# Routed sums of a macaron block: the expert weights applied on ScalarE, the adds joined by pairs

### What does this kernel compute?

```python
def _L0_ffn_ref(x, ...):                  # x is normalised; 1024 tokens, H = 256, 8 experts
    topk_idx, topk_w = _route(x2d, router_weight, e_score_correction_bias)   # top 2 of 8
    cw = zeros((T, E)).at[arange(T)[:, None], topk_idx].add(topk_w)
    # every expert's MLP, weighted by cw, summed:
    routed = sum(cw[:, e, None] * _mlp(x2d, gate_w[e], up_w[e], down_w[e]) for e in range(E))
    return routed + _mlp(x, shared_gate_w, shared_up_w, shared_down_w)

x = x + 0.5 * _L0_ffn_ref(_layernorm(x), ...)    # first sparse pass
x = x + _L0_attn_ref(_layernorm(x), ...)         # 16 heads, 4 groups, window 128
x = x + 0.5 * _L0_ffn_ref(_layernorm(x), ...)    # second sparse pass, same weights
```

### What does the change do?

For pairs 1 to 3 ScalarE multiplies each 128x256 block of `yab` by its weights in place, and VectorE adds both tiles of a pair in one 128x512 instruction, twice. For pair 0 the first product is still multiplied and added by VectorE, tile by tile; ScalarE weighs only the second, and the pair is loaded in two transfers of one tile each. That is 2 + 3 x 4 = 14 ScalarE instructions behind each pass. Behind the first one, those of pair 3 stand after the normalisation of pairs 0 and 1 and ahead of the split of their transposes.

```diff
@@ SyncE
-                for b in range(PAIRS):
+                for t in range(2):
+                    sp.dma_start(yab[:, 0, t].rearrange("p a h -> p (a h)"), pairs[:, 0, t]).then_inc(s_yt[t], 16)
+                for b in range(1, PAIRS):
                     sp.dma_start(yab[:, b].rearrange("p t a h -> p t (a h)"), pairs[:, b]).then_inc(s_yl[b], 16)
@@ ScalarE
+            def weigh(f, b):
+                if b == 0:
+                    act.wait_ge(s_wts, 2 * f + 2)
+                else:
+                    act.wait_ge(s_yl[b], 16 * (f + 1))
+                for a in range(0 if b else 1, TOPK):
+                    for t in range(2):
+                        if b == 0:
+                            act.wait_ge(s_yt[t], 16 * (f + 1))
+                        i = act.activation(yab[:, b, t, a, :], yab[:, b, t, a, :], ACT.Copy,
+                                           scale=wts[:, 1 - a, 2 * b + t:2 * b + t + 1])
+                    i.then_inc(s_z, 1)
...
+            weigh(0, 0)
+            weigh(0, 1)
             mid_inv_std(0)
+            weigh(0, 2)
             mid_inv_std(1)
             normalise_pair(0)
             normalise_pair(1)
+            weigh(0, 3)
             highs(1, 0)
             mid_inv_std(2)
...
             ffn(1)
+            for b in range(PAIRS):
+                weigh(1, b)
@@ VectorE
-                dve.tensor_reduce(wts[:, 0, ts], v3(kept[f][h], E), AX_X, ALU.add)
+                dve.tensor_reduce(wts[:, 0, ts], v3(kept[f][h], E), AX_X, ALU.add).then_inc(s_wts, 1)
...
             def combine(f, b):
-                dve.wait_ge(s_yl[b], 16 * (f + 1))
-                for a in range(TOPK):
-                    for t in (2 * b, 2 * b + 1):
-                        i = dve.scalar_tensor_tensor(out=x[:, t, :], in0=yab[:, b, t % 2, a, :], scalar=wts[:, 1 - a, t:t + 1],
+
+                xs = x[:, 2 * b:2 * b + 2, :]
+                if b == 0:
+                    for t in range(2):
+                        dve.wait_ge(s_yt[t], 16 * (f + 1))
+                        i = dve.scalar_tensor_tensor(out=x[:, t, :], in0=yab[:, 0, t, 0, :], scalar=wts[:, 1, t:t + 1],
                                                      in1=x[:, t, :], op0=ALU.mult, op1=ALU.add)
-                    if a == 0:
-                        link(i)
-                i.then_inc(s_fin, 1)
+                else:
+                    dve.wait_ge(s_z, 7 * f + 2 * b)
+                    i = dve.tensor_tensor(xs, yab[:, b, :, 0, :], xs, ALU.add)
+                link(i)
+                dve.wait_ge(s_z, 7 * f + 2 * b + 1)
+                dve.tensor_tensor(xs, yab[:, b, :, 1, :], xs, ALU.add).then_inc(s_fin, 1)
```

More of the change, by code:

```diff
@@ L269, in macaron_kernel @@
         s_yl = [sem(f"s_yl{k}") for k in range(TT // 2)]
+        s_yt = [s_yl[0], sem("s_yt")]
+        s_z = sem("s_z")
+        s_wts = sem("s_wts")
         s_fin = sem("s_fin")
```

### What does the profiler show before the change?

The page is one execution under the profiler, slowest core; times in us unless marked ns, Lnnn a source line. Parts: engine busy times, 40 slices in busy tenths (PEclk is TensorE's granted clock), DMA queues, the critical chain, the costliest instruction groups (busy, mean ns, idle before and its releaser), DMA issues.

```text
span 339.4 us, 6957 instructions
## 1 busy us (share of the span) xinstructions
PE 299.4 (88%) x1880; PEld 249.2 (73%) x1880; DVE 265.6 (78%) x736; ACT 205.8 (61%) x626; POOL 176.1 (52%) x251
## 2 busy tenths in 40 slices
PE   8998998999999899799999988778999999999800
PEld 3776967899984488697777876667889789899700
DVE  4988897866767985979889889989888877666636
ACT  2565944477651467979899878674557355666500
POOL 7247732576772057746556545533177326767710
PEclk9989999999999999969999999999999999999955
DMA  6989656244315203444322322920023623432246
GB/s 216 266 206 276 209 144 207 68 128 111 82 70 178 90 13 83 101 96 94 70 65 63 74 60 43 280 58 2 9 102 135 185 84 90 126 97 79 79 153 232
DMA packets 50741, 40.06 MB, mean 118 GB/s; under 512 B 14091, under 2 KB 45583, under 8 KB 50576
## 3 DMA queue, kind: packets, MB, share of 16 engines
q1 hardware_dynamic: 46960, 31.16, 33.8%
q0 software_dynamic: 3744, 8.47, 7.1%
HBM read 21.54 MB, written 13.60 MB: 104 GB/s over the span
## 4 chain that ended last, share of the span: by engine, by line
DVE 23%; PE 22%; POOL 15%; ACT 14%; issue 12%; DMA 11%; SPq 0%; POOLq 0%; DVEq 0%; ACTq 0%
PE psum L985 14%; POOL y_dram L584 9%; ACT prob L888 8%; DMA y_dram<-y,yi 4%; POOL xg_dram L566 3%; POOL yi L578 3%; DVE x L1573 3%; DVE psum L1681 3%; DVE nmax L1684 2%; DMA xg<-xg_dram 2%; DMA yab<-y_dram 2%; ACT pall L907 2%; DVE xa L1371 1%; DMA x<-x_in 1%; DVE bst L1343 1%
## 5 line engine op out<-in xcount | busy, mean ns | idle before, releaser
L584 POOL DMA_INDIRECT y_dram<-y,yi x46 | 48.6, 1058 | 37.3 <-ACT y L757 17.9
L649 POOL TENSOR_SCALAR_AFFINE_SELECT pcur<-pall 128x512 fp32r<-128x512 f32 x64 | 41.3, 649 | 40.3 <-ACT pall L907 29.7
L888 ACT ACTIVATE prob<-psum,nmax 128x128 f32<-128x128 f32 x128 | 45.6, 381 | 8.5 <-DVE nmax L1684 8.2
L566 POOL DMA_INDIRECT xg_dram<-xa,idx x32 | 33.6, 1049 | 30.5 <-DVE idx L1474 21.4
L1088 PE MATMUL psum<-dnw,uh 128*128 x184 | 38.8, 303 | 0.7 <-DVE uh L1567 0.7
L985 PE MATMUL psum<-guh,th 128*128 x92 | 33.6, 366 | 2.9 <-DVE tl L1550 2.8
L1095 PE MATMUL psum<-zeros 128*128 128x512 bf16 x140 | 34.5, 400 | 1.5 <-POOL zeros L520 1.5
L743 ACT ACTIVATE sg<-psum 128x176 f32<-128x176 f32 x46 | 14.6, 318 | 28.7 <-PE psum L985 28.7
L985 PE MATMUL psum<-guh,tl 128*128 x92 | 29.8, 324 | 0.0
L985 PE MATMUL psum<-gul,th 128*128 x92 | 29.6, 322 | 0.0
L1088 PEld LDWEIGHTS psum<-dnw,uh 128*128 128x128 f32 x184 | 28.1, 189 | 1.7 <-issue 1.5
(11 more groups left out here) (260 smaller groups left out, 916.3 us busy)
## 6 DMA issues: line engine op xcount, KB each, us to landing
xg<-xg_dram SPq DMA_DIRECT2D x46, 130.0 KB, 2.3
graw<-w_blocks SPq DMA_DIRECT2D x22, 256.0 KB, 5.3
yab<-y_dram SPq DMA_DIRECT2D x8, 512.0 KB, 5.1
qring<-qs SPq DMA_DIRECT2D x64, 64.0 KB, 2.1
xg_dram<-padrow SPq DMA_DIRECT2D x17, 130.0 KB, 3.0
wsm<-w_small SPq DMA_DIRECT2D x1, 1216.0 KB, 6.9
sraw<-w_blocks SPq DMA_DIRECT2D x3, 384.0 KB, 5.8
out_dram<-x SPq DMA_DIRECT2D x4, 256.0 KB, 2.2
```

The lines of the kernel that those rows point to most:

```text
L566: pool.indirect_dma_start(xg_dram, bass.IndirectOffsetOnAxis(ap=idx[:, a, t:t + 1].bitcast(U32), axis=0), xa[:, t, :], None, bounds_check= ...
L584: pool.indirect_dma_start(y_dram, bass.IndirectOffsetOnAxis(ap=yi[:, s:s + 1].bitcast(U32), axis=0), y[:, s % YR, :], None, bounds_check=T ...
L649: pool.affine_select(out=pcur[:, s, w, :].rearrange("p (h q) -> p h q", h=QG), in_=pall[:, s, w, :].rearrange("p (h q) -> p h q", h=QG), c ...
L888: i = act.activation(prob[:, s, h * P:(h + 1) * P], bank[2 * s + h // 2][:, lo:lo + P], ACT.Exp, bias=nmax[:, s, h:h + 1], accum_out=psums ...
```

### What were the times without the change?

| what | us |
|---|---|
| time, median of 3 runs (lowest to highest) | 340.91 (340.26 to 342.75) |
| the profiled execution: its time / its span | 341.15 / 339.4 |
| busy: PE, DVE, ACT, POOL | 299.4 (88%), 265.6 (78%), 205.8 (61%), 176.1 (52%) |
| `yab<-y_dram` loads, 512 KB each, median from issue to landing (x8) | 5.1 |
| ScalarE copy of 128x512 in SBUF (`hh<-act_h`, L729) | 0.632 each |
| VectorE subtraction of 128x512 in SBUF (`hl<-act_h,hh`, L1509) | 0.688 each |
| VectorE multiply-and-add of 128x256 (`x<-yab,wts,x`, L1573) | 0.479 each |

### Faster or slower?

Change in run time: +1.2%.

The kernel takes 344.49 us at the median (343.74 to 346.91, 4 runs) against 340.59 before (339.99 to 342.75, 4 runs): a ratio of 1.0125, 95% interval 1.0082 to 1.0168. It got slower.

A forecast was written before the change was run, and what follows sets the result against it. Both places were taken to lie on the path, with a serial ScalarE chain replacing VectorE's at the end. Sum: 340.9 + 0.7 (end) + 0.5 (middle) = 342.1 us; predicted 342.0 us, range 340.0 to 343.8.

The forecast's parts named there:

- Less whatever the loads gain: End of second pass: the later end, 0.5 to 1.5 us, shrinks by whatever earlier landings bring; no size given, 0.7 us taken.
- 0.7 for the whole end: End of the second pass: the last add comes 0.5 to 1.5 us later, less any gain from loads; 0.7 us taken.
- A chain on ScalarE of the same length as the one on VectorE: End: twelve ScalarE instructions, 0.41 to 0.49 us each from 331.3, replace VectorE's serial chain, so the tempting gain is lost.
- The middle: Behind the first pass: pair 3's weighing ahead of the split loses about 1 us, partly hidden; 0.5 us passed on.
- The forecast gain of 0.8 us in the start of the normalisation: Behind the first pass: VectorE saves about 0.5 us a pair, so normalisation starts about 0.8 us earlier than 115.63.

### Why was the prediction wrong?

The prediction gave 342.0 us, with a range of 340.0 to 343.8; measured were 344.49 us, 1.25% over before (interval 0.82% to 1.68%). It had the direction of the change and not its size.

**The main cause, in two parts.** The first load, cut into two tiles, delays the large loads behind it, and ScalarE's weighing of pair 3 stands ahead of the split of the transposes that the attention's projections wait for. With the whole change the ratio to the kernel before was 1.0125, and 1.0175 (1.0132 to 1.0218) when it was measured again; with the first load whole again and all else as changed, 1.0069 (1.0031 to 1.0107); with, besides, those four ScalarE instructions moved behind the split, 0.9987 (0.9955 to 1.0018), on the same chip as the 1.0175. The rest of the change, 24 of its 28 ScalarE instructions in their places and the joined adds, costs and gains nothing that these runs can tell from noise.

**"Less whatever the loads gain": the step that failed.** The prediction took the landings of pairs 1 to 3 from the kernel before and allowed the tile-wise load only to bring them forward; a delay stood in its sum at nothing. The tiles did land early, 2.6 to 3.1 us after their issue. But the second pair, which the prediction put at 5.2 us behind the first issue in the second pass, landed at 7.3 us; with the first load whole again it was 5.15. That moved the end of the last add from 10.85 to 13.0 us behind the first issue, 2.2 us, where the prediction had 0.7 for the whole end. The traffic in the first pass shows a hole: 201 to 279 GB/s for three microseconds, where the kernel before had 379 to 410. The Trainium skill, DMA: Bandwidth & Descriptors, Anatomy of one DMA, gives a single transfer (issued from GpSimd) about 2.0 us plus its bytes over 436 GB/s. By that a tile would take 2.6 us, an estimate from the page that the trace bears out (2.6 to 3.1); it does not cover the 6.47 us of the large load behind the tiles. The measurement decides: for a transfer behind others of its queue, as here, the formula is not enough.

**A chain on ScalarE of the same length as the one on VectorE: right in kind, its price too high.** The prediction gave ScalarE 0.41 to 0.49 us an instruction and put the end 0.5 to 1.5 us later. Twelve took 4.90 us, 0.41 each, the low edge, against 0.43 for a multiply-add on VectorE (twelve took 5.21 us). With the first load whole, the last add ended 10.85 to 10.93 us behind the first issue, against 10.73 before: 0.1 to 0.2 us later. So the exchange is even to within 0.2 us. The 0.7 us taken for it were too many, in part by a slip of reading: 336.43, which the prediction took for the end before the change, is the end of the fifteenth of the sixteen multiply-adds, and the last one ends at 336.84 (329.91 + 6.92, rounded). From there its own sum would have given 0.1 to 1.1 us. The Trainium skill, VectorE: DVE Perf Modes, The TRN2 errata, gives a ScalarE instruction from SBUF to SBUF 224 cycles beside its elements at 1.2 GHz, 0.40 us for 256 elements as an estimate from the page; the trace agrees with 0.40 from start to start (4.90 us less the last one's 0.49, over eleven).

**Both engines behind the landing of pair 1.** In the kernel before, VectorE had pair 0 to work on for 1.7 us and was done with it 5.5 us behind the first issue, 0.4 us after pair 1 had landed; so it could take a landing up to 0.4 us later at no cost. ScalarE, which has only two instructions for pair 0, waits for that landing in any case (3.3 us in the changed kernel), and every delay reaches the end in full. The traces have 5.2 us from the landing of pair 1 to the last add with VectorE alone, and 5.7 us with ScalarE weighing. So the two parts of the change add to each other by some 0.4 us, an estimate from these rows, which the prediction did not see. With the tile-wise load and no weighing on ScalarE the last add came 0.9 us later than before, not 2.2, mostly because pair 1 landed earlier there, at 6.4 us in place of 7.3. In four passes with the tile-wise load and ScalarE weighing it landed at 6.3 to 7.4 us, in two with VectorE combining alone at 5.9 and 6.4; whether that is chance or the busier engines, no run here separates.

**The middle: right in kind, too small.** The prediction saw that four weighing instructions ahead of the split would cost more than VectorE saves and took 0.5 us. From the first load's issue to the first value projection it was 14.0 us before and 15.8 with the change. The place alone costs 1.4 us: 15.1 with the load whole, 13.7 with the four instructions moved behind the split as well. The tile-wise load adds 0.7 us here (15.8 against 15.1), since pair 1 comes late to the weighing, although alone it wins 0.8 (13.2). The forecast gain of 0.8 us in the start of the normalisation was half there with the load whole (10.1 us behind the first issue, and 10.5 before) and was lost to the late pair 1 in the changed kernel (10.8).

**What stays open.** Moving the four instructions changed the time by 0.8% (1.0069 to 0.9987, on different chips), 2.8 us, and the trace shows 1.4 us at that place. From the first value projection to the second pass's first load it was 208.0 us in the profiled execution with the four ahead of the split and 205.5 in that with them behind it; between 220 and 240 us TensorE ran at a granted clock of 0.50 for 6.8 us in the first and for half of that in the second. Such stretches lie elsewhere in each execution, and no run here separates chance from the kernel in them. In one execution of the whole change TensorE stood idle for 1.96 us at 115.6 to 117.6 us and then ran at 0.50 until 121.1 us; in the other the gap was 1.12 us and the clock stayed at 1.00. That cost nothing up to the first value projection, which waited for the split in both. Nor did the parts add up: weighing behind the first pass alone measured 1.0009 (0.9970 to 1.0047), behind the second alone 0.9949 (0.9912 to 0.9987), both 1.0069. The tile-wise load alone measured 1.0039 (0.9998 to 1.0081), not clear of noise. And from the last add to the end of the span it was 3.3 to 3.5 us wherever ScalarE weighed behind both passes and 2.5 to 2.6 elsewhere, a term of 0.7 us that the prediction did not have; the traces show only that a small part of the last store's traffic drags on.

### What carries over to other kernels?

Splitting the first load of a queue to start earlier moves the loads behind it too: look at when the next ones and the last bytes land, not only the first. Handing work from one engine to another of the same speed gains only where the second idles at that place; put it behind what others wait for, here into ScalarE's 1.9 us of waiting for a variance. And before engines are made to wait for a later landing, ask what the old order had to do meanwhile, and for how long that would have covered a delay: here 0.4 us.

### What was not expected of the hardware?

- Two loads of 256 KB followed by loads of 512 KB from the same queue: the first large one took 5.0 to 6.6 us to land in six passes, where the second of four loads of 512 KB took 4.6 to 4.9 in ten, and the traffic fell to 201 to 279 GB/s for three microseconds in the first pass of the changed kernel. With eight loads of 256 KB it fell to 272 GB/s for one microsecond in the first pass and to 242 to 303 for three in the second.
- 1.96 us of idle TensorE behind a long row of filler matmuls was followed by 3.4 us at a granted clock of 0.50; 1.12 us in another execution of the same kernel was not.
